# First-layer queries and keys by halves, and keys written into their padded tile by ScalarE

### Which function is being tuned?

```python
x = L0_attn_x                                    # (8, 512, 128)
xn = layernorm(x)
s = attention_rope_causal(xn, Wq, Wk, Wv, Wo)    # 16 heads of 8; softmax(QK^T / sqrt(8))
g = silu(xn + onehot(argmax(xn @ gate_w.T)) * (xn @ expert_w[e].T summed over e))
x = x + s * g
xn = layernorm(x)
s = attention_alibi(xn, ...)                     # no mask; scores + slopes[h] * (k - q); biases
g = silu(top2_moe(xn, Wg, W1, W2))               # 8 experts, hidden 256, relu
return x + s * g
```

### Which lines change?

In the first layer, queries and keys are projected, rotated, split and selected by halves of 256 positions, and the scores of the first half of queries wait for the first half of keys only. ScalarE writes the first layer's selected keys straight into `k_heads`, by 32 rows for each head, and the same for the first group's second half in the second layer; the other keys of the second layer go by 8 transfers that take all groups at once. ScalarE writes the zeros of `k_heads` (from the bfloat16 zeros in `warm_in`) and the ones of the second layer's `v_ext`; GpSimd keeps the ones of the first layer's. VectorE copies the first group's queries, in place of its keys. `places` is loaded with the first transfers, not late. The two products of one head's scores in a half follow each other. A third bank may hold outputs. All ranks and several nominal times of the scheduler are new, so that the orders of all engines differ, and `warm` matmuls fill only nominal gaps above 0.482 us (0.344 before).

```diff
+def sel_reader(n, g):
+    return DVE if n == "q" and g == 0 else ACT_E
+
+
+def placed_at_once(l, n, g, t):
+
+    return n == "k" and (l == 0 or (g, t) == (0, 1))
+
+
 def keys_of(l, qb):
     return P * (qb + 1) if l == 0 else SEQ
+
+
+def key_pieces(l, t):
+
+    return HALVES[:t + 1] if l == 0 else HALVES
...
-WARM_GAP = 0.344
+WARM_GAP = 0.482
...
-SLACK = {PE: 0.004, ACT_E: 0.0, DVE: 0.042, POOL: 0.017, SP: 0.0}
+SLACK = {PE: 0.0, ACT_E: 0.15, DVE: 0.0, POOL: 0.18, SP: 0.0}
...
     for g in range(GROUPS):
-        add(("zero", 0, g), RANK["zero"] + g, [], (POOL, 1.85))
+        for i in range(2):
+            add(("zero", 0, g, i), RANK["zero"] + 2 * g + i, [], (ACT_E, 1.03))
...
-        for t in PIECES[l]:
-            piece = RANK["piece"] * t
-            wide = 1.0 if l == 0 else 0.5
-            turned = [(("xnT", l, h), ACT_E) for h in (HALVES if l == 0 else (t,))] + (["second"] if l else [])
+        for t in HALVES:
+            piece = RANK["piece"] * t if l else RANK["later"] * t
+            turned = [(("xnT", l, t), ACT_E)] + (["second"] if l else [])
...
+                add(("kz", 1, t), b + piece + RANK["kz"],
+                    [(("sel", 1, "k", g, t), sel_reader("k", g)) for g in range(GROUPS) if not placed_at_once(1, "k", g, t)]
+                    + [(("st", 0, g, 1, i, m), PE) for g in range(GROUPS) for i in range(len(T_PARTS[0][1])) for m in range(MEMBERS)],
+                    (SP, 0.7 * MEMBERS), (QUEUE, 2.3))
 
         before = {"s": None, "st": None, "pv": None}
...
-            pieces = PIECES[l]
-            rows = [(("sel", l, "q", g, t if l else 0), ACT_E)] + [(("kz", l, g, piece), QUEUE) for piece in pieces]
+            pieces = key_pieces(l, t)
+            rows = [(("sel", l, "q", g, t), sel_reader("q", g))] + [(("sel", l, "k", g, piece), ACT_E) if placed_at_once(l, "k", g, piece) else (("kz", l, piece), QUEUE)
+                                                               for piece in pieces]
...
-            for i, blocks in enumerate(S_PARTS[l][t]):
-                for m in range(MEMBERS):
+            for m in range(MEMBERS):
+                for i, blocks in enumerate(S_PARTS[l][t]):
...
-                    add(step, base + (MEMBERS * i + m) / len(S_PARTS[l][t]), rows + follow("s", step), (PE, COLUMN * sum(columns)),
+                    add(step, base + m + i / len(S_PARTS[l][t]), rows + follow("s", step), (PE, COLUMN * sum(columns)),
...
-MOST = {"S": 3, "T": 3, "W": 4, "O": 2, "Y": 2}
+MOST = {"S": 3, "T": 3, "W": 4, "O": 3, "Y": 2}
...
+    "places": (("places", SEQ),),
     "expert0": (("expert0", E * D),),
-    "places": (("places", SEQ),),
...
-LATE = ("places", "w1", "w2")
+LATE = ("w1", "w2")
...
         rows_stored = {(l, t): ctx.enter_context(nc.semaphore(f"rows_stored{l}_{t}")) for l in LAYERS for t in PIECES[l]}
-        k_moved = {(l, g, t): ctx.enter_context(nc.semaphore(f"k_moved{l}_{g}_{t}")) for l in LAYERS for g in range(GROUPS) for t in PIECES[l]}
...
-                    g, t = step[2:]
-                    c = piece_cols(l, t)
-                    sp.wait_ge(*W.emptied(("sel", l, "k", g, t)))
-                    if l == 0:
-                        sp.wait_ge(*heads_zeroed.at(("zero", 0, g)))
-                    else:
+                    t = step[2]
+                    c = piece_cols(1, t)
+                    moved = [g for g in range(GROUPS) if not placed_at_once(1, "k", g, t)]
+                    sp.wait_ge(*W.emptied(last_of(ACT_E, [("sel", 1, "k", g, t) for g in moved])))
+                    for g in moved:
                         sp.wait_ge(*W.filled(last_of(PE, [("st", 0, g, 1, i, m) for i in range(len(T_PARTS[0][1])) for m in range(MEMBERS)])))
                     for m in range(MEMBERS):
                         rows = slice(ROWS * m, ROWS * m + ROWS)
-                        sp.dma_start(k_heads[rows, g, m, c].bitcast(F32), k_rows[rows, g, c].bitcast(F32)).then_inc(k_moved[l, g, t], 16)
+                        sp.dma_start(k_heads[rows, moved[0]:, m, c].bitcast(F32), k_rows[rows, moved[0]:, c].bitcast(F32)).then_inc(k_moved[t], 16)
                 else:
                     t, e = step[2:]
                     c = piece_cols(l, t)
...
-                    for h in HALVES if l == 0 else (t,):
-                        pe.wait_ge(*W.emptied(("xnT", l, h)))
+                    pe.wait_ge(*W.emptied(("xnT", l, t)))
                     W.take(pe, step)
-                    w, c = col[f"w{n[0]}{l}" + n[1:]], piece_cols(l, t)
+                    w, c = col[f"w{n[0]}{l}" + n[1:]], cols_of(t)
                     pe.matmul(bank[:, c], w, xnT[l][:, c], start=True, stop=True).then_inc(full, 1)
                 elif kind in ("gate", "v"):
...
                     g, m = divmod(h, MEMBERS)
-                    pe.wait_ge(*W.emptied(("sel", l, "q", g, t if l else 0)))
-                    for piece in PIECES[l]:
-                        pe.wait_ge(k_moved[l, g, piece], 16 * MEMBERS)
+                    pe.wait_ge(*W.emptied(("sel", l, "q", g, t)))
+                    for piece in key_pieces(l, t):
+                        if placed_at_once(l, "k", g, piece):
+                            pe.wait_ge(*W.emptied(("sel", l, "k", g, piece)))
+                        else:
+                            pe.wait_ge(k_moved[piece], 16 * MEMBERS)
                     W.take(pe, step)
                     for qb, c in S_PARTS[l][t][i]:
                         n = keys_of(l, qb)
...
-                    c = piece_cols(l, t)
+                    c = cols_of(t)
                     if l == 0:
                         act.wait_ge(*full_done.at(("full", 0, n, t)))
-                        nc.scalar.copy(part[n, "hi"][:], rope_a[n]).then_inc(hi_done.sem, 1)
+                        nc.scalar.copy(part[n, "hi"][:, c], rope_a[n][:, c]).then_inc(hi_done.sem, 1)
                     else:
...
                 elif kind == "sel":
                     n, g, t = step[2:]
-                    c = piece_cols(l, t)
+                    c = cols_of(t)
                     act.wait_ge(*W.filled(step))
-                    if n == "k":
-                        act.wait_ge(loaded["rows"], 16)
-                        if l == 1:
-                            act.wait_ge(k_moved[0, g, 0], 16 * MEMBERS)
-                        ins = nc.scalar.activation(k_rows[:, g, c], W.bank(step)[:, c], ACT.Identity, bias=col["minus_rows"])
-                    elif l == 0:
+                    if n == "q" and l == 0:
                         ins = nc.scalar.copy(q_rows[:, g, c], W.bank(step)[:, c])
-                    else:
+                    elif n == "q":
                         act.wait_ge(*slope_step.at(("slopes", 1)))
                         act.wait_ge(*W.emptied(("mT", 0, g, t)))
                         ins = nc.scalar.activation(q_rows[:, g, c], W.bank(step)[:, c], ACT.Identity, bias=slope_col[:, g:g + 1])
+                    else:
+                        act.wait_ge(loaded["rows"], 16)
+                        if not placed_at_once(l, n, g, t):
+                            ins = nc.scalar.activation(k_rows[:, g, c], W.bank(step)[:, c], ACT.Identity, bias=col["minus_rows"])
+                        else:
+                            if l == 0:
+                                act.wait_ge(*heads_zeroed.at(last_of(ACT_E, [("zero", 0, g, i) for i in range(2)])))
+                            else:
+                                act.wait_ge(*W.filled(last_of(PE, [("st", 0, g, 1, i, m) for i in range(len(T_PARTS[0][1])) for m in range(MEMBERS)])))
+                            for m in range(MEMBERS):
+                                rows = slice(ROWS * m, ROWS * m + ROWS)
+                                ins = nc.scalar.activation(k_heads[rows, g, m, c], W.bank(step)[rows, c], ACT.Identity,
+                                                           bias=col["minus_rows"][rows])
                     ins.then_inc(W.free_sem(step), 1)
+                elif kind == "zero":
+                    g, i = step[2:]
+                    if step == steps_of(ACT_E, ("zero",))[0]:
+                        act.wait_ge(warm_set, 1)
+                    nc.scalar.copy(k_heads[:, g, 2 * i:2 * i + 2, :], warm_in[:].unsqueeze(1).to_broadcast([P, 2, SEQ])).then_inc(heads_zeroed.sem, 1)
+                elif kind == "ones":
+                    act.wait_ge(warm_set, 1)
+                    nc.scalar.activation(v_ext[1][:].rearrange("p k h r -> p (k h r)").rearrange("p (a c) -> p a c", c=SEQ),
+                                         warm_in[:].unsqueeze(1).to_broadcast([P, NBLK * HEADS * ROWS // SEQ, SEQ]), ACT.Identity,
+                                         bias=1.0).then_inc(ones_set[1].sem, 1)
                 elif kind == "ohT":
                     c = piece_cols(l, step[2])
                     act.wait_ge(*W.filled(step))
...
                 elif kind == "proj" and l == 0:
-                    n, turned = step[2][0], len(step[2]) == 2
```

(102 more changed lines are left out.)

3 lines of the change are left out of this document (1 added, 2 removed), and 10 rows, old and new, of the table RANK.

### Where does the old version spend its time?

One profiled execution on the slowest core, in us unless ns is written; L12 is line 12 of the kernel. 1 busy time (PEld: TensorE's weight loads), 2 busy tenths in 40 slices (PEclk: granted clock), 3 DMA queues, 4 the chain that ended last, 5 costly groups with the idle time before them and its releaser, 6 DMA issues.

```text
span 193.7 us, 3959 instructions; the slowest of 8 cores (186.9 to 193.7 us)
## 1 busy us (share of the span) xinstructions
PE 168.1 (87%) x1245; PEld 124.8 (64%) x1245; DVE 118.1 (61%) x347; ACT 93.9 (48%) x212; POOL 54.4 (28%) x92
## 2 busy tenths in 40 slices
PE   7429995976399999999988699499999999999993
PEld 3114764854256786775666588488598688679751
DVE  6872929870648997837464298279489469620031
ACT  3001470643104575797076236345597379379520
POOL 8970000459355222321109102900030000000011
PEclk9955999999669999999999999979999999999999
DMA  6940033289920000000135127300000000000000
GB/s 122 283 142 0 0 84 85 69 165 318 329 98 2 2 5 0 3 0 3 29 110 171 43 38 166 104 0 3 2 3 0 3 0 2 30 0 0 3 0 27
DMA packets 7699, 11.85 MB, mean 61 GB/s; under 512 B 1384, under 2 KB 5112, under 8 KB 7424
## 3 DMA queue, kind: packets, MB, share of 16 engines
q1 hardware_dynamic: 7536, 11.47, 22.0%
q10 hardware_dynamic: 144, 0.13, 0.2%
HBM read 9.20 MB, written 0.29 MB: 49 GB/s over the span
## 4 chain that ended last, share of the span: by engine, by line
PE 57%; SPq 16%; DMA 10%; DVE 7%; issue 4%; POOL 3%; ACT 1%; DVEq 0%; ACTq 0%; POOLq 0%
PE bank L730 11%; PE bank L748 11%; SPq L625 11%; PE bank L714 10%; SPq L636 5%; PE bank L807 5%; DMA x_mid<-in_places 5%; PE bank L798 4%; PE bank L790 4%; PE bank L669 3%; DVE xn L997 3%; DMA expert_rows<-ohT 3%; DMA k_heads<-k_rows 2%; PE warm_ps L661 2%; PE bank L757 2%
## 5 line engine op out<-in xcount | busy, mean ns | idle before, releaser
L874 ACT ACTIVATE probs<-bank 128x512 f32<-128x512 f32 (+1 forms) x112 | 55.7, 571 | 34.6 <-PE bank L730 26.1
L714 PE MATMUL bank<-k_heads,q_rows 128*128 128x512 f32 (+3 forms) x128 | 47.8, 433 | 6.2 <-DMA k_heads<-k_rows 4.0
L1073 DVE TENSOR_REDUCE row_max<-bank 128x1 f32<-128x512 f32 x64 | 40.1, 681 | 11.9 <-PE bank L714 11.8
L730 PE MATMUL bank<-q_maxed,k_heads 128*128 128x256 f32 x224 | 41.8, 302 | 4.8 <-DVE xn L1088 4.8
L730 PEld LDWEIGHTS bank<-q_maxed,k_heads 128*128 128x128 f32 x224 | 34.5, 192 | 9.4 <-issue 6.9
L1070 DVE CUSTOM_DVE_ANT_0 bank<-bank,in_second_s 128x256 f32<-128x256 f32 (+2 forms) x64 | 29.6, 518 | 8.4 <-PE bank L714 8.4
L714 PEld LDWEIGHTS bank<-k_heads,q_rows 128*128 128x128 f32 x128 | 22.9, 195 | 12.5 <-issue 9.9
L748 PE MATMUL bank<-probs,v_ext 128*32 128x256 f32 (+1 forms) x448 | 25.3, 367 | 0.3 <-ACT probs L874 0.2
L1150 POOL CAST max_part<-row_max 128x8 fp32r<-128x8 f32 x16 | 3.2, 200 | 78.9 <-DVE row_max L1073 45.4
L1167 POOL TENSOR_TENSOR spread<-xnT,spread 128x256 f32<-128x256 f32 (+1 forms) x24 | 21.3, 911 | 11.8 <-DMA spread<-expert_rows 11.8
L661 PE MATMUL warm_ps<-warm_in 128*128 128x384 bf16 x85 | 19.7, 366 | 1.3 <-DVE warm_in L918 1.3
(11 more groups left out here) (119 smaller groups left out, 183.4 us busy)
## 6 DMA issues: line engine op xcount, KB each, us to landing
spread<-expert_rows SPq DMA_DIRECT2D x8, 256.0 KB, 7.3
in_w_s<-in_w SPq DMA_DIRECT2D x2, 1024.0 KB, 13.5
spread<-expert_rows SPq DMA_DIRECT2D x16, 128.0 KB, 6.4
k_heads<-k_rows SPq DMA_DIRECT2D x16, 64.0 KB, 2.0
k_heads<-k_rows SPq DMA_DIRECT2D x32, 32.0 KB, 2.9
in_second_s<-in_second SPq DMA_DIRECT2D x1, 645.5 KB, 9.0
in_rope_s<-in_rope SPq DMA_DIRECT2D x1, 512.0 KB, 6.2
in_expert_s<-in_expert SPq DMA_DIRECT2D x1, 512.0 KB, 9.8
```

The costliest lines, as they stand in the source:

```text
L714: mm = pe.matmul(bank[:, c:c + n], q_rows[:, g, P * qb:P * qb + P], k_heads[:, g, m, 0:n], start=True, stop=True)
L730: mm = pe.matmul(bank[:, c:c + queries(t, q0)], k_heads[:, g, m, P * kb:P * kb + P], q_maxed[:, g, q0:HCOLS * (t + 1)], start=True, stop=True)
L874: nc.scalar.activation(probs_of(l, g, t)[:, i, m, 0:n], W.bank(step)[:, 0:n], ACT.Exp, scale=1.0 / SQRT_DK)\
L1073: ins = dve.tensor_reduce(most, scores, AX.X, ALU.max)
```

### How fast was the old version?

| | |
|---|---|
| time, median of 2 runs | 196.5 us (195.69 to 197.31) |
| the profiled execution: time, span | 195.46 us, 193.7 us |
| spans of the 8 cores | 186.9 to 193.7 us |
| busy: TensorE, VectorE, ScalarE, GpSimd | 168.1, 118.1, 93.9, 54.4 us |
| chain that ended last | TensorE 57%, queue of SyncE 16%, transfers 10%, VectorE 7% |

### What was predicted before the run?

The prediction took waits for chains of small steps or transfers, between stretches of full TensorE, as what the change could shorten: 9 + 5 + 1.5 + 2.5 - 1 = 17 to 18 us off 196.5, giving 178.5 us, range 171 to 187.

### Faster or slower?

Run time went down by 5.4%.

The changed kernel takes 184.06 us (median of 11 runs), against 195.64 us for the kernel before (median of 10 runs beside them): a ratio of 0.946, 95% interval 0.941 to 0.950. That is 5.4%, or about 10.6 us (11.6 by the medians). In 1 of 12 executions of the changed kernel the four cores of one die were granted a clock of about 0.84, and it took 198.4 us; the ratio leaves it out.

What follows compares the result with a forecast made beforehand.

Steps and rivals of the forecast that it cites:

- Start, 9 us kept of 11 to 12: First layer's start: zeros on ScalarE and no key transfers bring first scores to 16 to 17 us; perhaps 9 us kept.
- a share of 1 us: Deduction of 1 us for fewer gaps for expert products to fill and for ScalarE's 32 small writes.
- Positions, 5 us: Late load of positions, which held VectorE 6.0 us and TensorE 4.8 us, goes: 5 us gained.
- 1.5 us more for the clock: After the pause for positions the clock fell; without that pause, about 1.5 us more gained.
- Layer turn, 2 to 3 us from fewer transfers: TensorE's 4.0 us wait for key transfers at the layer turn: eight larger ones for 32 give back 2 to 3.
- The way to end slower that the prediction held strongest: ScalarE's zeros and 32 writes delay first-layer exponentials, fewer warming matmuls leave TensorE at 1.2 GHz: about 202 us; slower 0.02.

### Why was the prediction right, and where its steps were off?

Main cause. The kernel became 10.6 us faster, and runs give a price to three things that left the path. The second layer's keys in 8 transfers instead of one set per group: with 28 transfers in the changed kernel it took 190.2 us instead of 184.1, 5 to 6 us more. Zeros off GpSimd: with zeros and ones put back it took 188.0 us, 3 to 4 more. Positions loaded early: alone, in the kernel before, 193.0 us against 195.7, 3.3 less by the ratio. By the ratios these are 5.0 + 2.8 + 3.3 = 11.1 us, about the whole gain. That the three add up is not shown: two were taken out of the changed kernel and one was put into the kernel before, and their intervals together leave about 2 us either way (an estimate from the three). The rest of the change (halves, keys written by ScalarE, new orders) would then be left with about nothing, but no run has it alone. The run with 28 transfers shows that it did something: the second layer's first scores came at 96.35 us there too, against 109.72 before, so their move is the work of the first group's direct writes or of the new orders, and the price of the transfers holds only with these in place.

The prediction was 178.5 us, range 171 to 187, and faster with a chance of 0.94; 184.1 us lies in the range. It foretold a gain of 17 to 18 us, and 10.6 came. That it lies in the range owes something to luck: a large miss in the first layer was half made up by one the other way behind it, of 5.3 us; without that it would have been at about 189 us, outside the range.

- Start, 9 us kept of 11 to 12. This is the step that failed. That GpSimd's memsets stretch VectorE's normalisation was right: 6.00 us became 1.30, and 6.00 again with the memsets back. It even ended at 7.0 us, and not at the 9 forecast, as the memsets had stretched a small step ahead of it too (1.28 us against 0.17). Yet the projections began only at 10.79 us (9 had been forecast, 14.87 before). Sending the keys past the queue was right too: the first scores start at 20.5 us instead of 28.05, where 16 to 17 had been forecast. But ScalarE, taken as idle, was made the bottleneck twice. First, its zeros (7.67 us) stood ahead of its copies of the transposed input, and TensorE waited 3.4 us. (With the copies moved ahead of half of the zeros, cores at an undisturbed clock took some 4 us less in all, but in each of 11 executions two to eight cores were held at a clock of 0.81, and the kernel took 196.9 us.) Second, I priced only the first four small writes into the path, and the rest at a share of 1 us. They took 0.47 us each; the 36 of both layers took 16.8 us, where 12 us for 32 writes had been the price. Between 20.5 and 32.2 us ScalarE had hardly a gap, and the first exponentials came only 2.7 us earlier than before. With three of the first layer's four small writes left out they came 4.5 us earlier still, and the kernel took 181.85 us.
- Positions, 5 us, and 1.5 us more for the clock. Mis-sized: 3.3 us in all, with the load moved alone. Under the wait for the load, TensorE had another one at the same place, of which 2.8 us stayed. The clock's stretch at half moved to 28 to 41 us, behind a wait of TensorE for ScalarE of 1.67 us; ten warming matmuls in that wait shortened the stretch, and the kernel took 0.8 us less by the medians and 1.9 by the ratios, neither clear of noise.
- Layer turn, 2 to 3 us from fewer transfers. Mis-sized the other way: 5 to 6. I took the price from TensorE's direct waits for key transfers (4.0 us). It left out that each transfer holds the queue for 0.6 us, and that the experts' rows stand in the same queue: with 28 transfers in the changed kernel they went out 7 us later, and TensorE waited 2.3 us for the experts' input. (Part of this is the order of that run: all 16 transfers of the first half stood ahead of those rows, in the kernel before only 4.)
- The way to end slower that the prediction held strongest, zeros and small writes that delay ScalarE's exponentials, named the right engine, but its cost ate 4.8 of the 7.5 us won at the first scores, and no more.

In sum, the first layer was to be 14.5 us shorter and was 3.7 (to the second layer's first transposes); the rest was to be 2.5 us shorter and was 7.8. The second miss made up half of the first.

### What carries over to other kernels?

Before work is moved to an idle engine, lay the moved work out in that engine's strict order: zeros that no one needs for 8 us held up a copy that everyone waited for. Then measure the new order on all cores: here the obvious repair lost more by the clock than it gained. Price many small operations by their fixed cost (here 0.47 us for 32x256 elements, against 0.48 us for 128x256), on the engine that the next stage needs. And count a transfer by the time it holds its queue, with all that stands behind it, not only by the wait that names it.

### What did the runs show of the hardware?

- GpSimd's memsets held VectorE's tensor_scalars up until they ended. A 128x2 tensor_scalar took 2.28 us beside them (it ended at 6.64 us, the memsets at 6.62) and 0.17 us without, and four of 128x128 took 6.00 us beside three memsets and 1.30 us without. The Trainium skill, "SBUF — State Buffer", section "Who interferes with whom", says that copies, casts and tensor_scalars that use VectorE's second port hold off GpSimd or wait for it for a whole instruction; these rows agree. A memset of VectorE (1.76 us) and one of GpSimd (1.80 us) ran at the same time; GpSimd's took the same 1.80 us later, without another beside it.
- There is a third level of TensorE's granted clock, 0.81. In the kernel with ScalarE's copies moved ahead it came on at 12 us, after TensorE had been busy without a gap from 7 us on, and lasted to 172 us but for two stretches at 0.50; it ended with TensorE still fully busy; that kernel's spans were 176 to 178 us on cores without it and 193 to 196 us with it. The Trainium skill, "TensorE: Matmul & The Clock Gate", section "Seeing it yourself", describes a peak-current limit of 13/16 of the clock that holds a whole die. The value agrees with that, the whole die does not: in one execution here two cores of a die ran at 0.82 and the other two at 0.98, and the measurement decides. So a reorder that makes the steps of the start earlier can lose more than it gains: 196.9 us against 184.1.
- Half clock lasted long: in the changed kernel the granted clock was 0.50 from 28 to 41 us on the slowest core, with TensorE busy in all of that time by the profile.
